# Reversed edges, scatters carried past the edge stage, and a final node stage on TensorE, in a two-layer graph network

### What is the reference?

```python
def _mlp(h, W, b, gamma, beta):
    h = relu(h @ W + b)
    mu = mean(h, axis=0); var = mean(square(h - mu), axis=0)
    return gamma * (h - mu) * rsqrt(var + EPS) + beta
node_feat = _mlp(x, W_node, b_node, g_node, beta_node)               # per node
edge_feat = _mlp(edge_attr, W_edge, b_edge, g_edge, beta_edge)       # per edge
message = concatenate([x[row], x[col], edge_feat], axis=1)           # row, col = src, dst
message = _mlp(message, W_msg, b_msg, g_msg, beta_msg)               # its mean and variance are over all edges
agg = segment_sum(message, col, num_segments=50000)
return agg + node_feat                                               # added to the residual x
```

### Which lines change?

- On the host, the edge arrays are reversed, so edges come by falling destination.
- The layer-1 edge stage now handles 6 node groups per step in place of 4 (first pass) and 5 (second pass), so both passes are through by group 33. It is written out without loops, and gathers and scatters read their row numbers straight from the whole tables.
- Only the first 33 groups scatter beside gathers. The sums of groups 33 to 46 are kept in a buffer `hold`. After the last gather come 3 groups' scatters in the edge stage; the other 13 (47, 48, then 36 to 46) are issued in the final stage.
- A table `need` is made on the chip. For each block q of 1024 nodes it holds one plus the last turn, in order of scattering, of a pair of edge tiles whose highest destination is at least 1024 q. SyncE waits for that count of pairs before it loads block q, from q = 0 upward.
- The final stage per 512 nodes: 4 transposes of `agg1` tiles on TensorE, a copy out of PSUM on ScalarE, 4 matmuls with a 97x96 matrix (scale on the diagonal, shift in the last row), one add of the residual on VectorE, in place. ScalarE's queue stores.

```diff
+LIVE, DRAIN = 33, 3
+HELD = EG - LIVE - 2
+SCATTER_ORDER = tuple(range(LIVE + DRAIN)) + (EG - 2, EG - 1) + tuple(range(LIVE + DRAIN, EG - 2))
+PAIRS = 2 * EG
+NB = NG // 2
+BLOCK = 2 * W
+assert sorted(SCATTER_ORDER) == list(range(EG))
+
+
+def tot_of(k, g):
+
+    if g < LIVE or g >= EG - 2:
+        return k.tot[:, g % 2, :, :]
+    i = g - LIVE
+    return k.hold[:, i * G * C1:(i + 1) * G * C1].rearrange("p (t c) -> p t c", c=C1)
+
+
+def scatter_pair(pool, k, aggrows, at):
+
+    g, pair = SCATTER_ORDER[at // 2], at % 2
+    if at:
+        for u in range(2):
+            pool.wait_ge(k.scattered[u], 16 * at)
+        settle_waits(pool, k.pool_mark)
+    for u in range(2):
+        j = 2 * pair + u
+        pool.indirect_dma_start(out=aggrows, out_offset=bass.IndirectOffsetOnAxis(ap=k.scatter_row[:, g * G + j:g * G + j + 1], axis=0),
+                                in_=tot_of(k, g)[:, j, :], in_offset=None, compute_op=ALU.add).then_inc(k.scattered[u], 16)
...
+        V = 6
+        U_END = -(-(NG + 1) // V)
+        BN_AT = U_END
+        Y_AT = BN_AT + 1
+        STEPS = EG + 4
+        assert Y_AT * V + NG <= (LIVE + 3) * V
...
+                for t in range(EG):
                     for half in range(2):
-                        if t.live(0):
-                            for j in (2 * half, 2 * half + 1):
-                                gather(t, j)
-                        if t.live(4):
-                            for j in (2 * half, 2 * half + 1):
-                                scatter(t, j)
-
-                steps(pool, step)
-                for u in range(2):
-                    pool.wait_ge(scattered[u], pairs_landed(EG))
+                        for j in (2 * half, 2 * half + 1):
+                            gather(t, j)
+                        if 0 <= t - 4 < LIVE:
+                            if half == 0:
+                                pool.wait_ge(tot_out, done(t - 4))
+                            scatter_pair(pool, k, aggrows, 2 * (t - 4) + half)
+                for g in range(LIVE, LIVE + DRAIN):
+                    for pair in range(2):
+                        scatter_pair(pool, k, aggrows, 2 * g + pair)
...
+                V_.scalar_tensor_tensor(dst_kept, k.dst_f[:, :], float(NODES), k.dst_f[:, :], ALU.is_lt, ALU.mult).then_inc(need_dve, 1)
+                dve.wait_ge(need_dve, 1)
+                n = 0
+                for first, end in ((0, LIVE + DRAIN), (EG - 2, EG), (LIVE + DRAIN, EG - 2)):
+                    some = dst_kept[:, first * G:end * G].rearrange("p (k u) -> p k u", u=2)
+                    last = V_.tensor_tensor(pair_max[:, n:n + 2 * (end - first)], some[:, :, 0], some[:, :, 1], ALU.max)
+                    n += 2 * (end - first)
+                last.then_inc(need_dve, 1)
+                dve.wait_ge(tables_made, 2)
+                V_.tensor_copy(turn[:, :], turn_i[:, :])
+                V_.tensor_copy(begin, begin_i[:, :])
+                dve.wait_ge(need_pe, 1)
+                V_.reduce_max(top[:, :], ps_n[0][0:PAIRS, 0:P], AX.X).then_inc(need_dve, 1)
+                dve.wait_ge(need_dve, 3)
+                V_.tensor_scalar(begin, begin, top[:, :], turn[:, :], ALU.is_le, ALU.mult).then_inc(need_dve, 1)
+                dve.wait_ge(need_pe, 2)
+                V_.reduce_max(last_turn[:, :], ps_d[0:NB, 0:PAIRS], AX.X).then_inc(need_dve, 1)
+                dve.wait_ge(need_pe, 3)
+                V_.tensor_scalar(k.need[:, :], ps_ef[0:1, 0:NB], 1.0, None, ALU.add).then_inc(need_dve, 1)
...
+                        if 2 <= g < LIVE:
+                            for u in range(2):
+                                act.wait_ge(k.scattered[u], 16 * 2 * (g - 1))
+                        if g >= EG - 2:
+                            for u in range(2):
+                                act.wait_ge(k.scattered[u], 16 * 2 * LIVE)
+                        if g == LIVE:
+                            act.wait_ge(sum_made, done(NG - 1))
+                        A.copy(tot_of(k, g), ps_tot[:, :, :]).then_inc(tot_out, 1)
...
+                pe.wait_ge(need_dve, 2)
+                T.transpose(ps_n[0][0:PAIRS, 0:P], pair_max, k.ident[:, :]).then_inc(need_pe, 1)
+                pe.wait_ge(need_dve, 4)
+                T.transpose(ps_d[0:NB, 0:PAIRS], begin, k.ident[0:PAIRS, 0:PAIRS]).then_inc(need_pe, 1)
+                pe.wait_ge(need_dve, 5)
+                T.matmul(ps_ef[0:1, 0:NB], last_turn[:, :], k.ident[0:NB, 0:NB], start=True, stop=True).then_inc(need_pe, 1)
...
-                steps(sp, step)
-                for s in range(4):
-                    sp.wait_ge(y_out[s], landed(-(-(NG // 2 - s) // 4)))
+                for q in range(NB):
+                    if q >= D:
+                        sp.wait_ge(T_made, 2 * (q - D) + 2)
+                    turns = sp.value_load(k.need[0:1, q:q + 1], min_val=1, max_val=PAIRS + 1)
+                    sp.wait_ge(k.pairs_done, turns)
+                    sp.dma_start(agg[:, q % D, :, :], d["agg1"][:, tiles(2 * q, 2 * G), :]).then_inc(agg_in[q % D], 16)
+                sp.wait_ge(stored, 16 * NB)
...
-                    if t.live(4):
-
-                        g, s = t.group(4), t.slot(4, 8)
-                        pool.wait_ge(shifts_made, done(g))
-                        pool.wait_ge(scaled, done(g))
-                        pool.tensor_tensor(y[:, s, :, :], y[:, s, :, :], agg[:, s, :, 0:C], ALU.add).then_inc(sum_made, 1)
-
-                steps(pool, step)
+                before = 2 * (LIVE + DRAIN)
+                for at in range(before, PAIRS):
+                    scatter_pair(pool, k, aggrows, at)
+                    pool.sem_inc(k.pairs_done, 1 + at if at == before else 1)
+                for u in range(2):
+                    pool.wait_ge(k.scattered[u], 16 * PAIRS)
+                pool.sem_inc(k.pairs_done, 1)
...
-                a_rows = a_row[:, :].rearrange("p (o c) -> p o c", o=1).broadcast_to([P, G, C])
-
-                def step(t):
-                    if t.live(5):
-
-                        g, s = t.group(5), t.slot(5, 8)
-                        dve.wait_ge(sum_made, done(g))
-                        V.tensor_tensor(y[:, s, :, :], y[:, s, :, :], k.R[:, tiles(g), :], ALU.add).then_inc(y_made, 1)
-                    if t.live(3):
-                        g, s = t.group(3), t.slot(3, 8)
-                        dve.wait_ge(agg_in[s // 2], landed(t.turn(3, 8)))
-                        V.tensor_tensor(agg[:, s, :, 0:C], agg[:, s, :, 0:C], a_rows, ALU.mult).then_inc(scaled, 1)
-
-                steps(dve, step)
+                dve.wait_ge(fold_made, 1)
+                settle(V.tensor_copy(w_fin[:, :], ps_w[:, :]))
+
+                for g in range(NG):
+                    dve.wait_ge(sum_made, g + 1)
+                    V.tensor_tensor(k.R[:, tiles(g), :], ps_o[g % 2][:, :, :], k.R[:, tiles(g), :], ALU.add).then_inc(y_made, 1)
 
             @block.scalar
             def _(act):
                 A = nc.scalar
                 act.wait_ge(setup, 4)
                 A.activation(sd[:, :], st[:, 1:2], ACT.Sqrt, bias=k.ln_eps[0:C, :]).then_inc(std_made, 1)
-                act.wait_ge(setup, SETUP + 1)
-
-                def step(t):
-                    if t.live(3):
-
-                        g, s = t.group(3), t.slot(3, 8)
-                        act.wait_ge(agg_in[s // 2], landed(t.turn(3, 8)))
-                        act.wait_ge(y_out[s // 2], landed(t.turn(3, 8)))
-                        for j in range(G):
-                            last = A.activation(y[:, s, j, :], c_row[:, :], ACT.Copy, scale=agg[:, s, j, C:C1])
-                        last.then_inc(shifts_made, 1)
-
-                steps(act, step)
+
+                def store(q):
+                    act.wait_ge(y_made, 2 * q + 2)
+                    act.dma_start(d["out"][:, tiles(2 * q, 2 * G), :], k.R[:, tiles(2 * q, 2 * G), :]).then_inc(stored, 16)
...
+                for g in range(NG):
+                    act.wait_ge(T_made, g + 1)
+                    if g >= 2:
+                        act.wait_ge(sum_made, g - 1)
+                    A.copy(aggT[:, g % 2, :], ps_T[g % 2][:, :]).then_inc(T_out, 1)
+                    if g % 2 == 1 and g >= 3:
+                        store((g - 3) // 2)
+                store(NB - 1)
 
             @block.tensor
             def _(pe):
                 T = nc.tensor
                 pe.wait_ge(setup, SETUP)
-                T.matmul(ps_a[:, :], a_col[:, :], k.ident[0:C, 0:C], start=True, stop=True)
-                T.matmul(ps_c[:, :], c_col[:, :], k.ident[0:C, 0:C], start=True, stop=True).then_inc(rows_made, 1)
+                T.matmul(ps_w[:, :], fold[:, :], k.ident[0:C, 0:C], start=True, stop=True).then_inc(fold_made, 1)
+                pe.wait_ge(setup, SETUP + 1)
+                for g in range(NG + 1):
+                    if g < NG:
+                        q, half = g // 2, g % 2
+                        if half == 0:
```

(190 more changed lines are left out.)

286 lines of the change are left out of this document (107 added, 179 removed).

### What does the profiler show before the change?

How to read it: one execution, slowest core, us unless ns; L and a number is a source line. 1 busy time by engine, 2 the same in 40 slices (tenths; PEclk the granted TensorE clock), 3 DMA queues, 4 the chain that set the end, 5 groups by cost and what they waited for, 6 DMA issues and landing times. The chain is left out here.

```text
span 2086.8 us, 32965 instructions
## 1 busy us (share of the span) xinstructions
PE 1436.2 (69%) x7262; PEld 1103.9 (53%) x7262; DVE 1060.9 (51%) x4111; ACT 678.4 (33%) x1671; POOL 1577.2 (76%) x1387
## 2 busy tenths in 40 slices
PE   2876666677666179999598888878698889961000
PEld 1655555555555146665366655556687778851000
DVE  3455555454554179999444443343222222212999
ACT  1222222222222059999433222222111111112665
POOL 4488888888886579998577877777777777764666
PEclk9999999999755589999688988887767786765555
DMA  8744444444443257676366656654455554423776
GB/s 316 228 96 94 95 85 93 93 93 94 95 95 65 17 178 229 226 227 214 121 169 141 149 131 138 138 139 87 99 106 105 105 105 98 91 34 70 236 237 213
DMA packets 195305, 278.89 MB, mean 134 GB/s; under 512 B 81798, under 2 KB 119686, under 8 KB 195246
## 3 DMA queue, kind: packets, MB, share of 16 engines
q1 hardware_dynamic: 119982, 229.88, 35.1%
q0 software_dynamic: 75264, 48.33, 19.2%
HBM read 162.03 MB, written 116.05 MB: 133 GB/s over the span
## 5 line engine op out<-in xcount | busy, mean ns | idle before, releaser
L337 POOL DMA_INDIRECT agg<-e_tot,e_scatter_idx x196 | 313.8, 1601 | 110.8 <-issue 58.8
L911 POOL DMA_INDIRECT agg<-e_tot,e_scatter_idx x196 | 315.0, 1607 | 81.9 <-issue 56.4
L323 POOL DMA_INDIRECT e_xs<-in_x,e_gather_idx x196 | 223.5, 1140 | 74.9 <-issue 58.9
L505 PE MATMUL e_ps_pre<-layer_w_e,e_eaT 97*128 97x96 f32 x392 | 129.3, 434 | 207.0 <-ACT e_h L470 180.2
L899 POOL DMA_INDIRECT e_h_src<-h,e_gather_idx x196 | 193.0, 985 | 60.5 <-issue 56.0
L899 POOL DMA_INDIRECT e_h_dst<-h,e_gather_idx x196 | 189.2, 965 | 59.7 <-issue 53.0
L505 PEld LDWEIGHTS e_ps_pre<-layer_w_e,e_eaT 97*128 97x128 f32 x392 | 104.9, 328 | 220.9 <-ACT e_h L470 167.0
L522 PEld LDWEIGHTS e_ps_tot<-e_msg,e_same_dst 128*128 128x128 f32 x784 | 171.0, 330 | 75.6 <-issue 71.7
L522 PE MATMUL e_ps_tot<-e_msg,e_same_dst 128*128 128x96 f32 x784 | 182.5, 427 | 3.7 <-DVE e_same_dst L411 3.7
L420 DVE COPY e_scatter_idx<-all_scatter_row 128x4 int32 (+1 forms) x49 | 8.3, 170 | 295.3 <-DMA agg<-e_tot,e_scatter_idx 295.3
L1238 POOL TENSOR_TENSOR f_y<-f_y,f_agg 128x384 f32<-128x384 f32 x98 | 108.9, 1111 | 62.7 <-DVE f_agg L1282 44.8
(11 more groups left out here) (148 smaller groups left out, 3593.0 us busy)
## 6 DMA issues: line engine op xcount, KB each, us to landing
e_dst_row<-in_dst_row SPq DMA_DIRECT2D x98, 256.0 KB, 3.4
agg<-n_zero SPq DMA_DIRECT2D x49, 388.0 KB, 3.1
f_agg<-agg SPq DMA_DIRECT2D x49, 388.0 KB, 3.4
agg<-e_zero SPq DMA_DIRECT2D x36, 524.0 KB, 9.0
all_x<-in_x SPq DMA_DIRECT2D x49, 384.0 KB, 3.4
n_agg<-agg SPq DMA_DIRECT2D x98, 192.0 KB, 2.6
h<-n_h SPq DMA_DIRECT2D x98, 192.0 KB, 1.9
e_node_in<-h SPq DMA_DIRECT2D x98, 192.0 KB, 4.3
```

The source lines that it names most:

```text
L323: pool.indirect_dma_start(out=xs[:, s, j, :], out_offset=None, in_=xrows, in_offset=bass.IndirectOffsetOnAxis(ap=gidx[:, s, j:j + 1], axis ...
L337: pool.indirect_dma_start(out=aggrows, out_offset=bass.IndirectOffsetOnAxis(ap=sidx[:, t.slot(6), j:j + 1], axis=0), in_=tot[:, t.slot(6), ...
L505: T.matmul(ps_pre[s][:, j, :], eaT[:, s, j * P:(j + 1) * P], k.w_e0[:, :], start=True, stop=False)
L911: pool.indirect_dma_start(out=aggrows, out_offset=bass.IndirectOffsetOnAxis(ap=sidx[:, t.slot(4), j:j + 1], axis=0), in_=tot[:, t.slot(4), ...
```

### What were the times without the change?

| | us |
|---|---|
| median of 3 runs | 2083.47 (2077.54 to 2083.55) |
| the profiled execution | 2089.31, its span 2086.8 |
| POOL (GpSimd) busy in the span | 1577.2 (76%) |
| PE (TensorE) busy | 1436.2 (69%) |
| DVE (VectorE) busy | 1060.9 (51%) |
| ACT (ScalarE) busy | 678.4 (33%) |

### What was expected?

GpSimd's issues were to pace the layer-1 edge stage, and scatters then node work the final stage. Fewer scatters -91, drain -14, final stage +137 and start +10 gave +42, to 2126 us, range 2092 to 2190.

### What happened to the run time?

New time over old: 1.094, so slower.

| | before | after |
|---|---|---|
| median of 4 runs, us | 2081.59 (2077.54 to 2083.55) | 2274.64 (2272.7 to 2285.21) |
| ratio | | 1.094, 95% interval 1.090 to 1.098 |
| span of the profiled execution, us | 2086.8 | 2283.4 |
| TensorE busy | 1436.2 | 1743.2 |
| GpSimd busy | 1577.2 | 1461.0 |

The kernel became 193 us slower. The forecast was slower too, but by 42 us, in a range of 2092 to 2190 that does not hold the time.

What follows compares the result with a forecast made beforehand.

Steps and rivals of the forecast that it cites:

- No overlap in the final stage: Final stage: block 0 needs all pairs and loads first, so 160 us of scatters precede 150 us of node work.
- +137 forecast: Final stage: 160 + 150 = 310 us in place of 173, a loss of 137 us.
- Twelve steps without scatters: Layer-1 edge stage: twelve steps lose their scatters, 7.6 us each, a gain of 91 us.
- a shorter drain: Last gather to the edge stage's end: 8 pairs, some 51 us, fall to 6 pairs, 37 us; gain 14 us.
- GpSimd sets the pace of the edge stage: Layer-1 edge stage: GpSimd's issues set the pace, 17.8 us per step of 8 gathers and 4 scatters.
- the forecast's +42: Whole kernel: net loss of 32 us plus 10 us at the start, to 2126 us.
- The prediction did look at the clock: Final stage: low TensorE clock after 160 us of idling would double node work at worst, hence the range's upper side.
- The start: Before the first scatter: six node groups per step, 24 of them ahead, and the table may add 10 us.
- The strongest way to the other side: Final stage: loads don't wait for all pairs, work overlaps, about 165 us; kernel some 1980 us; faster 0.08.

### Why the prediction had the direction right and the size wrong

**The main cause.** The kernel became 193 us slower mainly for two reasons. In the layer-1 edge stage TensorE, not GpSimd, became the pace, at half clock (0.50) through the second node pass; over the two node passes this cost 146 us of the profiled span, some of it in a queue of loads. With SyncE's edge loads moved to the end of a step and TensorE's and VectorE's work in the order of the kernel before, the kernel took 2143.7 us in place of 2274.6, the same matmuls done. And the final stage's 49 loads stand behind all scatters, since the block at the head of the queue is the one that needs the last pair: from the last gather to the end it cost 105 us. With the blocks taken from the highest down (late scatters going to a spare table) the kernel took 2189.5 us. With all of these edits at once (the late scatters again going to a spare table) it took 2054.1 us, 1.3% less than before the change (ratio 0.987, 0.984 to 0.990). The forecast had the second reason and not the first.

**No overlap in the final stage: right.** The prediction read from the table of counts that block 0 needs every pair and that SyncE takes block 0 first, so that 160 us of scatters and 150 us of node work would stand one behind the other. Measured: 156 and 136 us, the stage 292 us in place of 172, with TensorE idle for 153.34 us before its first transpose. That is +120 us for +137 forecast. Both terms came out a little lower: a pair took 5.9 us on average (147.2 us for 25) where 6.14 were counted, and a node group 1.31 us from start to start at high clock where at most 1.5 were.

**Twelve steps without scatters, and a shorter drain: right.** Gathers alone were put at 10.2 us a step; they took 10.0. From step 35 to the last gather the kernel gained 87.7 us, for 91 forecast. The drain behind the last gather was put at 51 us before and 37 after; it took 56 and 42, the same gain of 14 us.

**GpSimd sets the pace of the edge stage: this step failed.** The prediction took the 17.8 us of a step over to steps with six node groups and gave the whole of the added TensorE work nothing but part of 10 us. Both passes got slower, by 40.8 and 105.5 us, 146 us together, nearly all of the 155 us by which the forecast's +42 missed the +197 of the profiled span (the other pieces missed by +23, +3 and -18 us). The failure has two parts, and the runs keep them apart.

- In the first pass (steps of 21.1 us on average in place of 18.0) it was SyncE's queue. The loads for the last node groups of a step stood behind two edge loads, and these behind a wait for compare results of that same step. With those two loads issued last the steps went to 17.9 us, and the kernel from 2274.6 to 2226.4. It is not the only way out: with five node groups per step and SyncE's queue untouched, the old order of TensorE's and VectorE's work, with the comparisons together and earlier, took first-pass steps from 19.3 to 18.0 us.
- In the second pass (most steps 25.1 us) it was the clock. TensorE was 97% busy at a granted clock of 0.50. With the wait of 0.8 us per step taken away it was busy for 260 of 260 us, and the clock was still 0.50, the steps 24.0 us. With one node group fewer per step, so five as before the change (84 of the 98 groups done), steps took 22.2 us, clock 0.52. Only the order of TensorE's and VectorE's work in a step brought it back: messages together, then transposes, edge features, gram and sums with few node groups between them, node groups at the end. Six groups per step then ran at 17.8 us and a mean clock of 0.67, and the kernel went from 2226.4 to 2143.7 us.

The prediction did look at the clock, but only for the final stage after its idle time. There TensorE went to the high level some 9 us after it began, and did no harm. In the trace before, the clock was already 0.74 in the second pass, and TensorE busy 83%, so that the pass ran on having the high level for part of each step. A sum of matmul times read at the high level says that six groups fit. At the low level the work of a step, 24.0 us, is longer than GpSimd's 17.8. That the clock falls is not the difference between the orders. After the change it fell while TensorE waited 4.1 us for VectorE between the node passes, at 1376 us, and was back at 1.00 only some 470 us later, with the node passes over. In the old order it fell in the same place behind a wait of 6.2 us, and again behind short waits for gathers, but it came back each time, once after 75 us of work without a gap. What was not priced is a stage whose clock, once down, hardly comes back while there is node work. (Not never: with only the order of the blocks turned, and so the same edge stage, the trace has a few rises of some 10 us in the second pass, one to a mean of 0.90 from 1440 to 1450 us.)

The Trainium skill, in "TensorE: Matmul & The Clock Gate", section "HAM oscillation — how this bites in real kernels", tells of a kernel whose clock falls back at every tile because TensorE waits for a transfer. In this case's second pass that is not the cause: without any wait, busy 260 of 260 us, the granted clock stayed at 0.50.

**The start: right in kind, too small.** Step 5 started 32.6 us later, for 10 forecast. GpSimd waited 27.84 us for the first sums, behind 24 node groups and the making of the table. It is not undone by the edits to the order of work and of blocks (26 us left with all of them). Five node groups per step in place of six brought it to 22 us, and the old order of work besides to 14 us, so a good part is the node groups ahead of the first sums; what the table costs by itself was not measured.

**The strongest way to the other side: not met, and too cheap.** The prediction priced overlapped final work at 165 us. With the order of the blocks turned it took 204, since the loads and stores fill the DMA engines (318 GB/s at a share of 1.01) and a pair of scatters then takes 8.5 us in place of 5.9.

What stays open is why the order of the matmuls keeps the clock down. The edit moved VectorE's comparisons along with TensorE's order; as TensorE waited for nothing without it, its own order is the likelier part, but the two were not tried apart.

### What carries over to other kernels?

When a stage is paced by one engine and work is added to another, price the added work at the low clock level too: if it does not fit there, one fall of the clock can leave the stage slow for hundreds of microseconds, even with an engine that never waits. The order of the work in a step can decide whether the clock comes back, and only a run told which order does. A count that releases loads is worth only what stands at the head of the queue allows: consume blocks in the order in which they become ready. And a load queue in program order makes every load wait for the semaphore of the one ahead of it, so loads that wait on the current step belong at its end.

### What did the runs show of the hardware?

- TensorE can be busy without a gap and stay at the 1.2 GHz level. With the edge loads last it was busy for 405 of 405 us (1340 to 1745) at a granted clock of 0.50, behind a wait of 14.96 us. The same matmuls in another order had 0.67 on average, and rose from 0.50 to 1.00 at about 1470 us after 75 us without a gap. In the final stage, transposes and short matmuls in turn brought it to 1.00 some 9 us after their start.
- Scatters that add into HBM slow down beside full DMA engines: a pair that waits for the pair before took 5.9 us alone and 8.5 us beside loads and stores at 318 GB/s. A single one took 3.3 us from issue to landing in the median after the change, 4.6 with the overlap.
- The Trainium skill, "DMA: Bandwidth & Descriptors", section "Anatomy of one DMA — SWDGE (gpsimd) path", gives about 2.0 us plus bytes over 436 GB/s for a transfer issued by GpSimd; for one scatter of 128 x 388 bytes that makes an estimate of 2.1 us. The trace has 3.1 us as the least and 3.3 as the median, so here the measurement decides.
